# One loaded choice of the second half summed by an identity product, and the end of TensorE's order changed

## The edit

On TensorE the second layer of step 13 is issued ahead of the first layer of step 14, and three of the four blocks of the first half's shared second layer stand between that first layer and the second layer of step 14. The second half's shared sum in PSUM is left open, and a product of the identity with the loaded choice 1 of that half (128 x 512, float32) is added to it. VectorE adds that bank last, in place of two adds; its other sums are in a new order for the second half.

```diff
--- before.py
+++ after.py
@@ -219,6 +219,7 @@
         scattered, first_gathered = sem("scattered"), sem("first_gathered")
         chosen_in = [[sem(f"chosen_in{k}{b}") for b in range(B)] for k in range(TOPK)]
         out_done, out_stored = sem("out_done"), sem("out_stored")
+        first_sums, second_sums = sem("first_sums"), sem("second_sums")
 
         block = ctx.enter_context(nc.Block())
 
@@ -659,17 +660,26 @@
                     first_mix(i - 2)
 
             dve.wait_ge(rows_in, 16)
-            for b in range(B):
-                whole = rows(TB * b, TB)
-                dve.wait_ge(shared_done, b + 1)
-                added = did(tt(whole, gu[:, 1 + 2 * b], whole, ALU.add))
-                for k in range(TOPK):
-                    dve.wait_ge(chosen_in[k][b], 16)
-                    after(added)
-                    ins = tt(whole, whole, chosen_y[:, k, TB * b:TB * b + TB].rearrange("p j d -> p (j d)"), ALU.add)
-                    if k == 0:
-                        added = did(ins)
-                ins.then_inc(out_done, 1)
+
+            def add(b, other, done):
+                return tt(rows(TB * b, TB), other, rows(TB * b, TB), ALU.add).then_inc(done, 1)
+
+            def loaded(k, b):
+                return chosen_y[:, k, TB * b:TB * b + TB].rearrange("p j d -> p (j d)")
+
+            dve.wait_ge(shared_done, 1)
+            add(0, gu[:, 1], first_sums)
+            dve.wait_ge(chosen_in[0][0], 16)
+            dve.wait_ge(first_sums, 1)
+            add(0, loaded(0, 0), first_sums)
+            dve.wait_ge(chosen_in[1][0], 16)
+            dve.wait_ge(first_sums, 2)
+            add(0, loaded(1, 0), out_done)
+            dve.wait_ge(chosen_in[0][1], 16)
+            add(1, loaded(0, 1), second_sums)
+            dve.wait_ge(shared_done, 2)
+            dve.wait_ge(second_sums, 1)
+            add(1, gu[:, 3], out_done)
 
         @block.tensor
         def _(pe):
@@ -744,11 +754,11 @@
                     pe.wait_ge(second_mixed, n - 1 - FC)
                 shared1_part(n, ("hi", "w_lo", "x_lo"))
 
-            def shared2(into, b):
-                for j in range(TB):
+            def shared2(b, blocks):
+                for j in blocks:
                     for c in range(FC):
-                        i = mm(into[:, P * j:P * j + P], hs[:, b, c, P * j:P * j + P], ws2_raw[:, P * c:P * c + P],
-                               start=(j == 0 and c == 0), stop=(c == FC - 1), skip_group_check=True)
+                        i = mm(gu[:, 1 + 2 * b, P * j:P * j + P], hs[:, b, c, P * j:P * j + P], ws2_raw[:, P * c:P * c + P],
+                               start=(j == 0 and c == 0), stop=(b == 0 and c == FC - 1), skip_group_check=True)
                 return i
 
             def turn_rows(b):
@@ -871,14 +881,20 @@
                 if i == 0:
                     busy(3, py[:, 0])
                     pe.wait_ge(w2_in, 16 * 2)
-                if i >= 1:
+                if 1 <= i < TILES - 1:
                     layer2(i - 1)
-            layer2(TILES - 1)
-
+                if i == TILES - 2:
+                    layer2(i)
             pe.wait_ge(first_mixed, 2)
             pe.wait_ge(ws2_in, 16)
-            for b in range(B):
-                shared2(gu[:, 1 + 2 * b], b).then_inc(shared_done, 1)
+            pe.wait_ge(mix_done, PHASES - SHARED - 1)
+            shared2(0, range(0, 3))
+            layer2(TILES - 1)
+            shared2(0, range(3, TB)).then_inc(shared_done, 1)
+            shared2(1, range(TB))
+            pe.wait_ge(chosen_in[1][1], 16)
+            mm(gu[:, 3], ident[:], chosen_y[:, 1, TB:2 * TB].rearrange("p j d -> p (j d)"), start=False, stop=True,
+               skip_group_check=True).then_inc(shared_done, 1)
 
 
 def kernel(**inputs):
```

## What the kernel has to compute

```python
x2 = x + relu(x @ w_down[b]) @ w_up[b]          # adapter, weights scaled by the condition of batch b
probs = softmax(x2 @ gate_W.T)                  # 1024 tokens, 8 experts
gates = the two largest of probs, 0 elsewhere
routed = sum over e of gates[:, e] * ((silu(x2 @ w1_e[e]) * (x2 @ w3_e[e])) @ w2_e[e])   # 128 -> 512 -> 128
shared = sum over n of ((silu(x2 @ w1_s[n]) * (x2 @ w3_s[n])) @ w2_s[n]) / 8             # 512 hidden in all
out = x + 0.5 * shared + 0.5 * routed           # (2, 512, 128), float32
```

## Baseline

| | |
|---|---|
| time, median of 3 runs | 103.63 us (102.95 to 103.83) |
| the profiled execution's own time | 103.74 us |
| its span in the trace | 101.9 us |
| TensorE busy | 93.2 us (91% of the span) |
| VectorE busy | 55.9 us (55%) |
| ScalarE busy | 53.6 us (53%) |
| GpSimd busy | 61.3 us (60%) |
| granted TensorE clock | 0.998 of full speed |

### Profiler output for the unedited kernel

One profiled execution on the slowest core, in us unless ns is written; L12 is line 12 of the kernel. 1 busy time (PEld: TensorE's weight loads), 2 busy tenths in 40 slices (PEclk: granted clock), 3 DMA queues, 4 the chain that ended last, 5 costly groups with the idle time before them and its releaser, 6 DMA issues.

```text
span 101.9 us, 2158 instructions
## 1 busy us (share of the span) xinstructions
PE 93.2 (91%) x747; PEld 83.8 (82%) x747; DVE 55.9 (55%) x143; ACT 53.6 (53%) x100; POOL 61.3 (60%) x84
## 2 busy tenths in 40 slices
PE   6999999998898899999999999999999999999800
PEld 2635778695588799999999999999999999999700
DVE  0047889999507778988757667553331133302390
ACT  5025699703678585576757484848386663210000
POOL 6998600005777787787778787877777772360000
PEclk9999999999999999999999999999999999999999
DMA  2999999983522123811110212233331111003822
GB/s 65 290 423 431 418 431 415 333 291 134 58 65 53 41 53 54 334 56 52 32 52 28 51 42 50 44 52 52 52 59 51 51 51 35 26 27 100 334 105 103
DMA packets 4460, 13.75 MB, mean 135 GB/s; under 512 B 1073, under 2 KB 1202, under 8 KB 3682
## 3 DMA queue, kind: packets, MB, share of 16 engines
q1 hardware_dynamic: 2514, 9.86, 25.7%
q0 software_dynamic: 1504, 3.13, 13.2%
q10 hardware_dynamic: 432, 0.62, 1.8%
HBM read 11.04 MB, written 2.57 MB: 134 GB/s over the span
## 4 chain that ended last, share of the span: by engine, by line
PE 68%; DVE 15%; DMA 9%; issue 3%; POOL 1%; ACT 1%; POOLq 0%; DVEq 0%
PE py L856 18%; PE gu L838 13%; PE gu L827 8%; PE gu L828 8%; PE gu L829 8%; DMA xg<-table,src_idx 3%; DMA late<-y_rows 3%; DVE base L669 3%; PE px L808 3%; PE gu L684 3%; DMA y_rows<-late,dst_idx 2%; PE gu L680 2%; DVE hot_slot L573 1%; PE gu L690 1%; PE py L703 1%
## 5 line engine op out<-in xcount | busy, mean ns | idle before, releaser
L320 POOL DMA_INDIRECT xg<-table,src_idx x23 | 25.4, 1105 | 18.5 <-DVE src_idx L588 11.8
L328 POOL DMA_INDIRECT y_rows<-late,dst_idx x23 | 25.3, 1101 | 9.9 <-issue 5.8
L629 DVE TENSOR_TENSOR h<-silu,gu 128x512 f32<-128x512 f32 x23 | 15.6, 686 | 22.6 <-PE gu L838 13.9
L856 PE MATMUL py<-w_raw,h 128*128 x184 | 23.1, 276 | 0.0
L856 PEld LDWEIGHTS py<-w_raw,h 128*128 128x128 f32 x184 | 21.7, 192 | 0.2 <-issue 0.2
L827 PE MATMUL gu<-xh,w_hi 128*128 128x256 f32 x64 | 18.7, 293 | 0.5 <-issue 0.4
L829 PE MATMUL gu<-xh,w_lo 128*128 128x256 f32 x64 | 18.1, 283 | 0.0
L828 PE MATMUL gu<-xl,w_hi 128*128 128x256 f32 x64 | 18.1, 283 | 0.0
L412 ACT ACTIVATE silu<-gu 128x512 f32<-128x512 f32 x23 | 13.7, 595 | 6.4 <-PE gu L829 3.2
L419 ACT ACTIVATE late<-py,slot_gate 128x128 f32<-128x128 f32 x23 | 8.4, 367 | 12.6 <-PE py L856 11.3
L838 PE MATMUL gu<-xs,wide 128*128 128x128 f32 x112 | 13.9, 278 | 0.7 <-ACT xs L408 0.7
(11 more groups left out here) (142 smaller groups left out, 117.8 us busy)
## 6 DMA issues: line engine op xcount, KB each, us to landing
w_raw<-in_w SPq DMA_DIRECT2D x6, 1024.0 KB, 9.9
table<-xr SPq DMA_DIRECT2D x2, 264.0 KB
wide<-in_x_cols SPq DMA_DIRECT2D x1, 512.0 KB, 4.2
ws_raw<-in_ws SPq DMA_DIRECT2D x1, 512.0 KB, 4.9
base<-in_x_rows SPq DMA_DIRECT2D x1, 512.0 KB, 3.9
late<-y_rows SPq DMA_DIRECT2D x2, 256.0 KB, 3.7
late<-y_rows ACTq DMA_DIRECT2D x2, 256.0 KB, 4.0
out<-base SPq DMA_DIRECT2D x2, 256.0 KB, 2.0
```

What stands on the lines that cost most here:

```text
L320: nc.gpsimd.indirect_dma_start(out=xg[:, u], out_offset=None, in_=table, in_offset=bass.IndirectOffsetOnAxis(ap=src_idx[:, u:u + 1], axis= ...
L328: nc.gpsimd.indirect_dma_start(out=y_rows, out_offset=bass.IndirectOffsetOnAxis(ap=dst_idx[:, u:u + 1], axis=0), in_=yb[:, u], in_offset=None,
L629: tt(h[:, i % 2, F * half:F * half + F], silu[:, n % 2], gu[:, 2 + n % 2], ALU.mult).then_inc(mix_done, 1)
L856: ins = mm(py[:, m % 2, 0:D], h[:, i % 2, stride * c + P * k:stride * c + P * k + P], w2_raw[:, bass.ds(e, 1), P * c:P * c + P].rearrange( ...
```

## Expected

TensorE bounds the kernel until the last first layer, then a serial chain through the last scatter, reloads, sums and store. Sum: 103.6 + 2.6 - 0.4 = 105.8 us; expected 105.7 us, range 104.9 to 106.4.

## Timing with the edit

The kernel now needs 2.8% more time.

The changed kernel took 106.44 us (median of 6 runs, 105.76 to 107.18) against 103.66 us before (102.95 to 104.17): a ratio of 1.028, with a 95% interval from 1.022 to 1.034. It is slower by 2.8 us. The profiled execution took 106.03 us, with a span of 104.2 us. The times and comparisons in this text leave out an execution over 1.5% above the fastest of its kernel (107.41 us of the changed kernel on the second chip, 104.96 and 105.0 us of the kernel before).

The account below looks back on a forecast made before the run.

Parts of the forecast that it names:

- The delay by the order: On TensorE: second layer 13 and three shared blocks ahead make second layer 14 start 2.7 us later, the last scatter 2.6 us.
- the wait for mix 14: On TensorE before second layer 14: a wait of only 0.8 us, filled with 2.74 us of shared blocks.
- The forecast's way to the other side: On TensorE: extra blocks delay second layer 14 only by what the mix wait left open; shift about 0.9 us, time 103.7 us.
- the scatter before the last would gain nothing: Scatter 13: no gain from the earlier second layer 13, as its copy stands behind first layer 14's silu on ScalarE.
- The gain by the sums: VectorE's final adds: four of five remain, saving 0.8 us; waiting for the identity product leaves 0.4 us of gain.
- the length of the identity product: On TensorE after the last load: 512 float32 columns take about 0.9 us plus latency, ready near 98.4 us.

## Afterwards

### Why the prediction was wrong, and where it was right

**The result was a slowdown by 2.8 us, 106.44 us against 103.66 us. Its main cause is the new order on TensorE, which starts the last scatter 2.43 us later.** Everything behind that scatter is serial: its landing, the reloads, the sums and the store. From VectorE's product of step 13 (mix 13), the last step that the change leaves alone, to the start of the last scatter it took 5.65 us before and 8.08 us after. With the new order alone, and the old sums, it took 8.08 us as well, and the kernel 105.42 us against 103.72 us; with the new sums alone it took 5.65 us, and the kernel 103.10 us.

**The delay by the order: right.** The forecast was that the second layer of step 13 and three shared blocks ahead of the last second layer cost 2.7 us there and 2.6 us at the scatter. Measured were 2.56 us at the second layer (from mix 13: 6.17 us against 3.61 us) and 2.43 us at the scatter. The two parts were measured apart: without the blocks the scatter started 0.92 us later than before, which is the swapped second layer (0.97 us of weight loads); the blocks add 1.51 us, since their 2.74 us are longer than the wait for mix 14 that they were to fill (forecast at 0.8 us; without the blocks TensorE's products stood idle there for 0.87 us). Without them the kernel took 104.29 us. The forecast's way to the other side, in which the blocks cost nothing beyond that wait and the shift is 0.9 us, is what the kernel without the blocks showed; with them it did not come about. That the scatter before the last would gain nothing was slightly off, as it started 0.34 us sooner after mix 13 (4.04 us against 4.38 us); nothing waited for it.

**The gain by the sums: right where the clock is full.** The forecast was that one of five adds is saved, 0.8 us, and that half of it is lost again, because the identity product waits for the last load to land: 0.4 us of gain. With the sums alone the stretch from the issue of the reloads to the end of the last add took 6.64 us against 7.05 us, a gain of 0.41 us. That the sum came out so closely is partly luck: VectorE waited 0.65 us for the product where 0.4 us was forecast, while the adds themselves took 0.90 us less (2.78 against 3.68 us) and the first of them started 0.17 us sooner behind the issue of the loads.

**The step that failed: the length of the identity product.** It was priced at about 0.9 us plus latency, by records made while TensorE was busy. In the changed kernel's first trace its two records took 1.98 us. TensorE had been idle for 3.4 us ahead of it, and the granted clock over it was 0.53 after 1.00 from 98 to 99 us: it fell from 2.4 to 1.2 GHz about 0.12 us behind the product's start. The last stretch then was 7.59 us, 0.54 us more than before in place of 0.4 us less. This term is mis-sized by about 0.9 us. The forecast's top of 106.4 us was passed by only 0.04 us, and a second set of executions of the same kernel had its median at 106.19 us. The idle time is partly a result of the order: with the old order TensorE was idle for 0.78 us ahead of the product and it took 1.12 us, and in the changed kernel the shared products were done long before the delayed loads landed. With 14 products on constant data in that gap, leaving 0.33 us idle, the product took 1.13 us at a granted clock of 1.00. So neither its size nor its fresh data made it slow.

**How often it is slow.** A second trace of the same changed kernel had 3.34 us of idle time and yet a product of 1.12 us: the clock fell just behind the product. Of the eleven executions of the changed kernel that the two comparisons use, the six with a mean granted clock of 0.976 or less took 106.62 us on average, and the five above it 105.83 us. One of the six, at 0.976, is the profiled execution with the slow product. The difference of 0.79 us is near the 0.86 us that the product differs by in the two traces. That these were the same two cases is an inference from the mean clock, since only two of the eleven have a trace, and the first 22 us, which differ by up to 1.2 us between traces whatever the change, can make a part of the difference. The five lie close to what was forecast, 105.7 us. That the filler keeps the clock up is seen in all ten executions with it: their mean granted clock was 0.992 or more, against 0.989 or less in the eleven without.

The Trainium skill, "TensorE: Matmul & The Clock Gate", section "What's actually happening", says that the clock has two levels, 1.2 and 2.4 GHz, and that idleness brings it back to the lower one; the granted clock of 1.00 and 0.50 in these traces agrees. The same section says that the chip's watch over TensorE's activity, which sets this clock, runs free and does not start with the kernel. The two traces, with the fall just behind the product's start in one and just behind its end in the other, agree with that, though no run here shows the watch itself.

### What to carry to other kernels

Filler work in an in-order queue should be no longer than the wait that it fills: here a wait of about 1 us got 2.74 us of work, ahead of the one product on which the serial end of the kernel hung. Moving an add from VectorE to TensorE at the very end is sure of its saving only if TensorE comes to it from work; price the product at both clocks, from the idle time ahead of it, and look at more than one trace. A later chain also makes the engines that wait for it idle longer, so two changes that are measured alone (here, by stages, +2.43 us and -0.41 us) need not add up to the two together (+2.97 us in the first trace of the changed kernel; in the second, where the product stayed fast, they did: +2.43 us and -0.39 us).

### What was not expected of the hardware

- The same program had its clock fall about 0.12 us behind the start of the product in one execution and behind its end in another, with idle times of 3.42 and 3.34 us ahead of it: 1.98 us against 1.12 us for one product of 128 x 512 in float32. In the first, the granted clock was still full when the product began.
- The last of four reloads of 256 KB landed 4.3 to 4.6 us after its issue in all eight traces, and the first add on a loaded choice started 3.2 to 3.4 us after the first issue. In the traces with the identity product, which hangs on the last transfer of the set, it started about 1.6 us behind that first add.
- The first 22 us of the same instructions ended up to 1.2 us apart between traces (slot indices at 22.09 to 23.25 us). A difference of spans between two traces therefore says little below a microsecond, while the stage from mix 13 to the scatter was 8.08 us in each of the five traces with the new order and three blocks.
